# Plain attention scheduled among expert units, one transfer per set of sums, inverses and shifts, and x5's weight products from 16-bit halves

### What is the reference?

```python
x = layernorm(x + L0_attn(x))   # linear recurrence over the sequence, then a squared leaky-ReLU MLP
x = layernorm(x + L0_ffn(x))    # 8 experts, 2 per token: relu(x W1 + b1) W2 + b2, weighted
x = layernorm(x + L1_attn(x))   # "plain" attention: 16 heads of 8, RMS norm of q and k
x = layernorm(x + L1_ffn(x))    # 4 attention experts, 2 per token:
#   logits = x @ router_w + router_b; probs = softmax(logits); top 2 experts of each token
#   for e in 4: q, k, v = xg@wq[e]+bq[e], xg@wk[e]+bk[e], xg@wv[e]+bv[e]   (16 heads of 8)
#       att = softmax(mask(0.5 * q k^T)); y = att v @ wo[e] + bo[e]; out[tokens] += prob_e * y
```

### What does the change do?

Program order: the expert units of the second group now carry five periods of attention instead of four, starting at unit 3 and spread to unit 11, with the 8 plain slots of period -2 all in one unit; layer-0 sums come two, not three, per unit. The first loads of the second group are issued at the first group's unit 11. The memsets of layer 1 move from the first attention slot to a step within layer 0. Each set of sums, inverses and shifts that went by 4 or 8 transfers goes by one (two for the expert attention's sums and inverses). Weights wq, wk and wv, x5 transposed and the routing rows are split into a 16-bit high and a 16-bit low half; each 32-bit product becomes three 16-bit products (high*high, high*low, low*high), and the weight rows' product one over both halves stacked. The negated maxima are kept and transposed in 16 bits. The experts' hidden products signal per half instead of per unit, and the 32-bit weights are loaded into o_e and on_e, which are not yet in use then.

```diff
+PRODUCTS = ((0, 0), (0, 1), (1, 0))
...
-        wq = sb("wq", [D, CHOICES, G, P])
-        wk = sb("wk", [D, CHOICES, G, P])
-        wv = sb("wv", [D, H * E1 * HD])
+        wq = sb("wq", [D, 2, CHOICES, G, P], F16)
+        wk = sb("wk", [D, 2, CHOICES, G, P], F16)
+        wv = sb("wv", [D, 2, H * E1 * HD], F16)
+        o_e = sb("o_e", [P, CHOICES, G, S])
+        on_e = sb("on_e", [P, CHOICES, G, S])
+        wq32 = on_e[:, 0].rearrange("p g s -> p (g s)")
+        wk32 = on_e[:, 1].rearrange("p g s -> p (g s)")
...
                 yield "experts", 0, n
-            prepared = [("attention", r, i) for r in range(FIRST_PERIOD, FIRST_SCORES) for i in range(SLOTS)]
+            prepared = [("attention", r, i) for r in range(FIRST_PERIOD, FIRST_SCORES + 1) for i in range(SLOTS)]
+            alone = SLOTS * (FIRST_SCORES - FIRST_PERIOD) - 1, SLOTS * (FIRST_SCORES - FIRST_PERIOD) + PLAIN_SLOTS
             summed = list(sums_of(0))
             done = 0
             for n in range(-1, UNITS + 1):
                 yield "experts", 1, n
-                yield from summed[3 * (n + 1):3 * (n + 2)]
-                upto = len(prepared) * max(n, 0) // UNITS
+                yield from summed[2 * (n + 1):2 * (n + 2)]
+                upto = (len(prepared) - 1) * max(n - 2, 0) // (UNITS - 2)
+                if alone[0] < upto < alone[1]:
+                    upto = alone[1]
                 yield from prepared[done:upto]
                 done = upto
+            yield from prepared[done:]
             rest = sums_of(1)
-            for r in range(FIRST_SCORES, B + 2):
+            for r in range(FIRST_SCORES + 1, B + 2):
                 for i in range(SLOTS):
                     yield "attention", r, i
-                    if i % 3 == 2:
+                    if i % 2:
                         yield from itertools.islice(rest, 1)
...
+                def constants_of_layer1():
+                    pool.memset(route[:], 1.0)
...
+                    pool.memset(k_split[:].bitcast(F32), 0.0).then_inc(pool1_ready, 1)
+                    pool.memset(v_l[:], 0.0).then_inc(pool1_ready, 1)
+                    pool.wait_ge(pool1_ready, 3)
+                    for e in range(1, E1):
+                        pool.memset(tri[:, e, 0:e], 1.0)
+                    pool.memset(k_split[:, :, :, SHIFT_L:SHIFT_L + 1], 1.0)
+                    for g in range(G):
+                        lo = PACK * (g % 2)
+                        last = pool.memset(v_l[:, :, :, J * g:J * (g + 1), lo:lo + HD], 1.0)
+                    last.then_inc(pool1_ready, 1)
+                    pool.wait_ge(pool1_ready, 4)
                 def slot(u):
                     if u == -60:
...
+                def first_loads(g):
+                    sp.wait_ge(z.table_ready, g + 1)
+                    sp.wait_ge(z.scattered[g], DMA * 2 * CT * GROUP_CHUNKS)
+                    for n in range(2):
+                        load_tokens(g, n)
+                        load_weights(g, n)
...
-                    if n == -1:
+                    if (g, n) == (0, -1):
                         sp.wait_ge(z.filled, DMA * FILLS * GROUPS)
-                        sp.wait_ge(z.table_ready, g + 1)
-                        sp.wait_ge(z.scattered[g], DMA * 2 * CT * GROUP_CHUNKS)
-                        for ahead in range(2):
-                            load_tokens(g, ahead)
-                            load_weights(g, ahead)
+                        first_loads(g)
                     if 0 <= n < UNITS - 2:
                         load_tokens(g, n + 2)
                     if n >= 1:
                         store_outputs(g, n - 1)
                     if 0 <= n < UNITS - 2:
...
             def attention_sync(sp):
-                def rows_of_sums(b, kind):
-                    for j in range(J):
-                        if kind is E:
-                            for c in range(CHOICES):
-                                row, to = ROW * j + 3 * HD * c, ROW * j + 16 * c
-                                sp.dma_start(sums_e[to:to + 16, :], o_e[row:row + 1, c, :, :]).then_inc(E.sums_landed, DMA)
-                        else:
-                            for c in range(2):
-                                row = ROW * j + PACK * c
-                                sp.dma_start(sums_l[row:row + PACK, :], o_l[row:row + 1, :, :]).then_inc(L.sums_landed, DMA)
+                def rows_of_sums(kind):
+                    if kind is E:
+                        for c in range(CHOICES):
+                            sp.dma_start(sums_e[c * P // 2:(c + 1) * P // 2, :],
+                                         o_e[3 * HD * c:P:ROW, c].rearrange("j g s -> j (g s)")).then_inc(E.sums_landed, DMA)
+                    else:
+                        sp.dma_start(sums_l[:], o_l[0:P:PACK].rearrange("j c s -> j (c s)")).then_inc(L.sums_landed, DMA)
                 def slot(r, i):
                     if i == 2 and through_memory(r - 1):
                         b = r - 1
                         sp.wait_ge(E.o_ready, G * (b + 1))
-                        rows_of_sums(b, E)
+                        rows_of_sums(E)
                     if i == 5 and through_memory(r - 1):
                         b = r - 1
                         sp.wait_ge(E.inverse_ready, b + 1)
                         if b > 0:
-                            sp.wait_ge(E.inverse_landed, J * DMA * b)
-                        sp.dma_start(scratch_e.rearrange("j (c x) -> (j c) x", x=64), inverse_e[:]).then_inc(E.inverse_stored, DMA)
+                            sp.wait_ge(E.inverse_landed, CHOICES * DMA * b)
+                        sp.dma_start(scratch_e.rearrange("c j (p x) -> (c j p) x", x=64), inverse_e[:]).then_inc(E.inverse_stored, DMA)
                     if i in (4, 9) and valid(r):
                         b, part = r, i // 9
                         sp.wait_ge(E.shiftT_ready, 2 * b + part + 1)
-                        for j in range(J):
-                            row = ROW * j + SHIFT_E
-                            sp.dma_start(q_high[row:row + 1, b % 2, 2 * part:2 * part + 2], shiftT_e[2 * j:2 * j + 2, :])\
-                              .then_inc(E.shift_landed, DMA)
+                        sp.dma_start(q_high[SHIFT_E:P:ROW, b % 2, 2 * part:2 * part + 2].rearrange("j g c s -> j (g c s)"), shiftT_e[:])\
+                          .then_inc(E.shift_landed, DMA)
                     if i == 10 and valid(r + 2):
                         sp.wait_ge(L.o_ready, 2 * (r + 3))
-                        rows_of_sums(r + 2, L)
+                        rows_of_sums(L)
                     if i == 7 and through_memory(r - 1):
                         b = r - 1
                         if b > 0:
                             sp.wait_ge(E.out_ps, T * b)
                         sp.wait_ge(E.inverse_stored, DMA * (b + 1))
-                        for j in range(J):
-                            sp.dma_start(on_e[ROW * j:ROW * (j + 1)].rearrange("p c g s -> p (c g s)"),
-                                         scratch_e[j].partition_broadcast(ROW)).then_inc(E.inverse_landed, DMA)
+                        for c in range(CHOICES):
+                            sp.dma_start(on_e[:, c].rearrange("p g s -> p (g s)"),
+                                         scratch_e[c].unsqueeze(1).broadcast_to([J, ROW, G * S])).then_inc(E.inverse_landed, DMA)
                     if i == 11 and valid(r - 2):
                         b = r - 2
                         sp.wait_ge(s.y_ready, b + 1)
@@ -1148,20 +1182,17 @@
                         b = r + 2
                         sp.wait_ge(L.inverse_ready, b + 1)
                         if b > 0:
-                            sp.wait_ge(L.inverse_landed, 2 * J * DMA * b)
+                            sp.wait_ge(L.inverse_landed, DMA * b)
                         sp.dma_start(scratch_l.rearrange("j (c x) -> (j c) x", x=32), inverse_l[:]).then_inc(L.inverse_stored, DMA)
                         if b > 0:
                             sp.wait_ge(L.out_ps, b)
                         sp.wait_ge(L.inverse_stored, DMA * (b + 1))
-                        for j in range(2 * J):
-                            sp.dma_start(on_l[PACK * j:PACK * (j + 1)].rearrange("p c s -> p (c s)"),
-                                         scratch_l[j].partition_broadcast(PACK)).then_inc(L.inverse_landed, DMA)
+                        sp.dma_start(on_l[:].rearrange("p c s -> p (c s)"),
+                                     scratch_l.unsqueeze(1).broadcast_to([2 * J, PACK, 2 * S])).then_inc(L.inverse_landed, DMA)
                     if i == 17 and valid(r + 3):
                         b = r + 3
                         sp.wait_ge(L.shiftT_ready, b + 1)
-                        for j in range(J):
-                            row = ROW * j + SHIFT_L
-                            sp.dma_start(qT[row:row + 1, b % 2], shiftT_l[G * j:G * (j + 1), :]).then_inc(L.shift_landed, DMA)
```

(150 more changed lines are left out.)

23 lines of the change are left out of this document (9 added, 14 removed).

### What did one profiled run look like?

The page is one execution under the profiler, slowest core; times in us unless marked ns, Lnnn a source line. Parts: engine busy times, 40 slices in busy tenths (PEclk is TensorE's granted clock), DMA queues, the critical chain, the costliest instruction groups (busy, mean ns, idle before and its releaser), DMA issues.

```text
span 1455.7 us, 30569 instructions
## 1 busy us (share of the span) xinstructions
PE 1211.5 (83%) x11664; PEld 731.8 (50%) x11664; DVE 960.3 (66%) x2280; ACT 731.7 (50%) x1244; POOL 662.6 (46%) x1054
## 2 busy tenths in 40 slices
PE   5887785667578889899898898989999988998985
PEld 3555674554234445555554555555555555555554
DVE  4789350544468777777776768777776767757544
ACT  3654332234233566565665556556565655653541
POOL 3367443734457246363452635446363433443430
PEclk7999898887655899999998999999998999999887
DMA  9801565551100001101011010101101011110110
GB/s 343 342 22 37 158 204 176 154 161 51 28 25 21 10 6 37 33 13 45 4 43 32 14 33 13 44 4 43 33 14 41 6 44 23 23 43 5 34 36 8
DMA packets 69480, 87.52 MB, mean 60 GB/s; under 512 B 22062, under 2 KB 54104, under 8 KB 65880
## 3 DMA queue, kind: packets, MB, share of 16 engines
q1 hardware_dynamic: 65240, 77.18, 18.1%
q0 software_dynamic: 4096, 8.40, 1.9%
HBM read 52.16 MB, written 32.21 MB: 58 GB/s over the span
## 4 chain that ended last, share of the span: by engine, by line
PE 42%; DVE 27%; SPq 7%; POOL 7%; ACT 7%; issue 6%; DMA 3%; DVEq 0%; ACTq 0%; POOLq 0%
PE ps L1663 19%; DVE mneg_e L1478 8%; PE ps L1741 7%; PE ps L840 4%; PE ps L1764 3%; PE ps L936 3%; SPq L1112 3%; DVE mneg_l L1478 3%; POOL gathered L544 2%; SPq L1108 2%; PE ps L949 2%; DMA sums_l<-o_l 1%; SPq L1130 1%; DVE o_e L1576 1%; POOL q_low L1195 1%
## 5 line engine op out<-in xcount | busy, mean ns | idle before, releaser
L1321 ACT ACTIVATE probs<-ps 128x1024 f32<-128x1024 f32 x384 | 389.4, 1023 | 256.5 <-PE ps L1663 255.5
L1478 DVE TENSOR_REDUCE mneg_e<-ps 128x2 f32<-128x512 f32 x512 | 336.7, 684 | 57.6 <-PE ps L1663 54.9
L1663 PE MATMUL ps<-k_high,q_high 32*128 32x256 f16 x1024 | 164.6, 284 | 46.5 <-DVE mneg_e L1478 37.3
L1478 DVE TENSOR_REDUCE mneg_l<-ps 128x2 f32<-128x512 f32 x256 | 167.4, 681 | 48.1 <-PE ps L1663 46.7
L1741 PE MATMUL ps<-probs,v_e 128*32 128x256 f32 x2048 | 139.8, 391 | 8.3 <-ACT v_e L1346 5.1
L1663 PE MATMUL ps<-q_high,k_high 32*128 32x256 f16 x1024 | 142.2, 278 | 3.6 <-ACT probs L1321 3.5
L1663 PE MATMUL ps<-q_low,k_high 32*128 32x256 f16 x1024 | 141.2, 275 | 0.0
L1663 PE MATMUL ps<-q_high,k_low 32*128 32x256 f16 x1024 | 140.1, 272 | 0.0
L1663 PE MATMUL ps<-kT,qT 32*128 32x256 f16 x512 | 75.9, 284 | 32.1 <-DVE mneg_e L1478 16.2
L1274 POOL TENSOR_TENSOR on_e<-o_e,on_e 128x512 f32<-128x512 f32 x60 | 75.5, 1270 | 58.5 <-DMA on_e<-scratch_e 58.5
L1663 PEld LDWEIGHTS ps<-k_high,q_high 32*128 32x128 f16 x1024 | 54.6, 93 | 92.4 <-DVE mneg_e L1478 61.3
(11 more groups left out here) (245 smaller groups left out, 2519.2 us busy)
## 6 DMA issues: line engine op xcount, KB each, us to landing
by_expert<-expert_w SPq DMA_DIRECT2D x12, 1536.0 KB, 14.2
expert_w<-in_expert_w SPq DMA_DIRECT2D x48, 321.0 KB, 3.5
on_e<-scratch_e SPq DMA_DIRECT2D x60, 256.0 KB, 4.8
tokens<-by_expert SPq DMA_DIRECT2D x48, 128.0 KB, 2.6
by_expert<-y_tokens SPq DMA_DIRECT2D x48, 128.0 KB, 1.9
on_l<-scratch_l SPq DMA_DIRECT2D x128, 32.0 KB, 1.8
sums_l<-o_l SPq DMA_DIRECT2D x128, 2.0 KB
q_high<-shiftT_e SPq DMA_DIRECT2D x128, 2.0 KB
```

Of the source, the lines that this page charges most:

```text
L1321: act.activation(probs[:, probs_slot(r, i)].rearrange("p j s -> p (j s)"), s_banks(i).rearrange("p j s -> p (j s)"), ACT.Exp, scale=0.5 if ...
L1478: v.tensor_reduce(to, tiles(max_bank(k)), axis=AX, op=ALU.max, negate=True).then_inc(kind.max_used, 1)
L1663: return pe.matmul(o, l, r, start=start, stop=stop)
```

### How fast was the old version?

| what | value |
|---|---|
| time, median of 3 runs (lowest, highest) | 1453.94 us (1443.96, 1461.76) |
| the profiled execution: its own time, its span | 1457.44 us, 1455.7 us |
| TensorE busy (matmul) | 1211.5 us, 83% of the span |
| VectorE busy | 960.3 us, 66% |
| ScalarE busy | 731.7 us, 50% |
| GpSimd busy | 662.6 us, 46% |
| chain that ended last, by engine | PE 42%, DVE 27%, SyncE's queue 7%, GpSimd 7%, ScalarE 7%, issue 6%, DMA 3% |

### What did the forecast say?

TensorE was taken to set the pace of a loop of about 61 us per batch. Products 56 us, transfers 16 and front 25 together save 97: 1454 less 97 is 1357 us, between 1315 and 1405.

### What happened to the run time?

Slower: a run takes 3.8% more time than it did.

The changed kernel takes 1514.08 us (median of 10 runs, 1505.83 to 1518.85) against 1458.94 us before (median of 10, 1443.96 to 1463.58): 1.0383 times as long, 95% interval 1.0343 to 1.0422. It is slower, where it was forecast faster. The profiled execution took 1494.48 us, less than any of the ten, with a span of 1492.7 us; before, the span was 1455.7 us. Its profile therefore shows some 20 us less of the loss than the medians.

The account below looks back on a forecast made before the run.

Parts of the forecast that it names:

- With one issue per set, 1 us per period comes off.: Transfers in the steady loop: VectorE's 2.1 us wait per period for plain sums shrinks by perhaps 1 us; 16 us in all.
- The products save 4.5 us of TensorE per period, of which 3.5 shorten it.: 16-bit products in the steady loop: 4.5 us less TensorE time, period 3.5 us shorter; 56 us over 16 batches.
- The front gives 25 us.: Poorly filled stretches at 238 to 306 and 351 to 403 us: earlier loads, constants and a moved period save 25 us.
- The feared way: TensorE waits 3 us per period for GpSimd's halves, extra weight loads, late expert units: about 1500 us; slower given 0.04.

### Why was the prediction wrong?

**The cause.** The kernel takes 1514 us instead of 1459 because the inverses of the expert attention, 1 MB per sequence, are broadcast to 128 partitions by two transfers whose source has an outermost size of 4 (four rows, each repeated 32 times). From the first issue to the start of GpSimd's multiplication they take 12.9 us (865.82 to 878.74), where four transfers of 32 rows each took 7.1 us (859.86 to 866.94), with the DMA engines 0.29 busy instead of about 0.69. GpSimd must have them, and works in order, so it stands 9.9 us instead of 3.7 us in each period; the rounding of k comes late, and TensorE waits for that, 50.1 us in 11 waits. In the period shown it stood 4.22 us and then ran at a granted clock of 0.50 for some 6 us, so part of the loss comes through the clock; over 560 to 1380 us the granted clock was 0.92, against 0.94 before and 0.94 with the broadcast by four transfers again. Three runs show it: the changed kernel with this broadcast alone by four transfers again took 1423 us, 91 us less; with the same two transfers from sixteen source rows it took 1419 us; and the kernel before with its four transfers made one, from four rows of 8 KB, and nothing else changed took 1616 us instead of 1456. That the same rows are read over and over is not what is slow: the four transfers that brought the 1423 us read the same eight rows of 4 KB, each 32 times. The Trainium skill has the rule in "DMA: Bandwidth & Descriptors", section "Why a DMA increments its semaphore by 16 and not by 1": the number of engines is the largest one up to 16 that divides the slowest dimension of both sides. By that these transfers have 4 of 16 engines, by estimate a share of 0.25; the traces agree as far as they go, with 0.29 (other traffic included) against 0.62 from sixteen rows. Which engines moved the data is in no row here.

**"With one issue per set, 1 us per period comes off."** This is the step that failed and turned the sign. It counted a set of transfers by its issues and by VectorE's wait for the sums of plain attention (27.1 us in 13 periods), and took the landing as given. Of all sets, the one with most bytes, the broadcast, was not costed at all, although GpSimd already waited 48.2 us for it in that stretch; that wait became 128.1 us, some 6 us more in each of 13 periods, and the mean period grew from 61.0 to 63.5 us where this step was to take 1 us off. The issues did vanish from the chain (SyncE's queue fell from 7% to 2%), and DMA rose from 3% to 14%. On the small sets the wait did go: with the broadcast by four transfers the wait for the plain sums is 1.5 us in all instead of 27.1 us. In the changed kernel it stayed at 28.1 us.

**"The products save 4.5 us of TensorE per period, of which 3.5 shorten it."** The work saved was put somewhat high, its effect much too high. One projection of q from 16-bit halves takes 0.76 us instead of 1.06, with 0.70 foreseen. With the broadcast repaired (four transfers again), TensorE is busy 1158.8 us instead of 1211.5 us over the span, 3.3 us per sequence. But the mean period, over 14 of them, fell only from 61.0 to 58.6 us, 2.4 us for products and transfers together. TensorE now waits more for VectorE's maxima: 73.9 us instead of 43.9 us from 556 to 1380 us. So TensorE did not set the pace alone; the two hand score tiles back and forth, and by these waits what TensorE saved was partly waited away. How the 2.4 us divide between products and transfers no run separates.

**"The front gives 25 us."** The earlier loads, the constants set in layer 0 and the period moved in among the expert units gave 4, up to the first store of inverses. TensorE's busy time from 238 to 306 us rose from 35.8 to 47.8 us, the first exponential of plain attention starts at 353.2 instead of 360.8 us and x5 is transposed 8.7 us earlier (392.0 against 400.7 us). More than half of that lead is lost again before the first store, at 539.2 instead of 542.8 us. In between GpSimd is busier, 44.3 us instead of 36.6 us from 400 to 460 us: more of the gathered sums of layer 0 stand there among the roundings of q and k (from 400 to 540 us 30 gathers, 29.4 us, instead of 20, 19.2 us). Just ahead of it, from 393.6 to 397.4 us, stand the memset of v_e (2.66 us; at 358.9 us before) and the halves of the first x5. That this is what takes the lead back is argued from the trace, not tried.

**The feared way** to a slower kernel was that GpSimd would make TensorE wait 3 us per period for the halves of x5, for about 1500 us in all. That 1514 us came out near it is luck. GpSimd was the engine that came late, but for the broadcast: with it repaired the kernel with all its halves is 2.4% faster than before, and no wait for the halves of x5 stands among TensorE's.

**The sum, as it came.** With the broadcast by four transfers again, the span is 1421.1 us, 34.6 us less than before: 4 from the front, 34 from 14 periods, and 3 lost at the end, against 97 forecast. The shape of the broadcast cost 91 us by the medians, more than all the rest gained.

**Open.** One transfer of 1 MB took 18.1 us and two of 512 KB took 12.3 us, both from four source rows; the rows are 8 KB in one and 4 KB in the other. The busy shares of the DMA engines are near each other, 0.24 to 0.27 and 0.28 to 0.29, at 61 to 68 and 100 to 103 GB/s; nothing here tells the reason.

### What carries over to other kernels?

When several transfers are merged into one, look at what becomes the outermost dimension of each side: a broadcast of four rows to 128 partitions has an outermost size of four, and here its data could be used 12.9 us after the first issue, against 7.1 us with four broadcasts of one row to 32 partitions. Small sets bore the merging here: VectorE's wait for the plain sums fell to 1.5 us once the large broadcast was repaired, and GpSimd's wait for the plain inverses, 256 KB from eight rows, from 18.8 to 5.4 us in all; what this alone was worth no run shows. A set with many bytes is to be costed by its landing time; look for the engine that already waits for it and for what stands behind it in program order. A low busy share of the DMA engines while the chain waits for one transfer is the sign to look for.

### What was not expected of the hardware?

The same bytes over the same two transfers took, from the first issue to the start of GpSimd's multiplication, 7.3 us from sixteen source rows (843.34 to 850.67) and 12.9 us from four, at DMA busy shares of 0.62 and 0.29. Others landed late beside the slow broadcast: the store of y, 128 KB, landed after a median of 2.0 us before and 6.7 us in the changed kernel, and after 1.9 us in the two kernels in which the broadcast was repaired. The lines are of the kernel before and of the changed kernel:

```profile
out<-y SPq DMA_DIRECT2D x16, 128.0 KB, 2.0
...
out<-y SPq DMA_DIRECT2D x16, 128.0 KB, 6.7
```
